# Sorted expert feed-forward: token numbers carried in the rows, tile results scattered to tokens at once, first tiles sorted by one-hot products

### What is the reference?

```python
def _L2_ffn_ref(x, W1, b1, W2, b2, Wr, br):
    routing_probs = softmax(x @ Wr + br)
    indices = argmax(routing_probs, axis=-1)
    out = zeros_like(x)
    for i in range(8):
        mask = (indices == i).astype(x.dtype)[..., None]
        xi = x * mask
        h = relu(xi @ W1[i] + b1[i])          # 128 -> 512
        out = out + (h @ W2[i] + b2[i])       # 512 -> 128
    return out
...
x = layernorm(x + _L2_attn_ref(x, ...))       # linear attention, two blocks earlier
x = layernorm(x + _L2_xattn_ref(ctx, x, ...))
x = layernorm(x + _L2_ffn_ref(x, ...))
```

### What was edited?

The table of bias rows moves out of `l2_switch` into a new class `ExpertRows`, whose parts run inside `l2_linear_attention` (its four POOL steps on the rest constants stand at the seventh of ten turns of POOL's loop). In `l2_switch` the rows of x are widened by four words, the first of which holds the token's number; an empty slot holds a number past all tokens. Each finished tile is scattered by these numbers to `y_rows` as soon as it is evicted, and three plain loads fetch the result in token order. The first four tiles are not read back from DRAM: VectorE makes one-hot blocks of slots from the places, and 16 fp32r products with x in two parts give the sorted, transposed rows directly. The other groups still come through DRAM, group 1 first. The rounding of the next blocks' weights moves into the tile loop.

```diff
+class ExpertRows:
+    N_B1, N = E * FC, E * FC + E
+    ROUNDS = ((0, 16, 4), (16, 32, 0), (32, 40, 4))
...
+    def tensor(self, pe):
+        k, S = self.k, self.S
+        W2 = k.group["L2w2"]
+        pe.wait_ge(S["b1_parts"], 1)
+        self.turn(pe, 0)
+        self.turn(pe, 1)
+        k.have(pe, "L2w1", "L2w2")
+        pe.wait_ge(S["others_b1"], 1)
+        pe.wait_ge(S["rows"], 1)
+        for e in range(E):
+            for f in range(FC):
+                ins = pe.matmul(k.psum[:, 6, 0:E], W2[:, (e * FC + f) * P:(e * FC + f + 1) * P], self.others[:, e, f * E:(f + 1) * E],
+                                start=(e == 0 and f == 0), stop=(e == E - 1 and f == FC - 1))
+        ins.then_inc(S["rest_ps"], 1)
+        pe.wait_ge(S["rest_parts"], 1)
+        self.turn(pe, 2)
+        pe.wait_ge(S["rows"], 3)
...
+    def split_rest(self, pool):
+        S, out, left = self.S, self.parts[:, self.N_B1:self.N, :], self.left[:, self.N_B1:self.N]
+        pool.wait_ge(S["rest"], 1)
+        pool.tensor_copy(out[:, :, 0], self.rest[:, :]).then_inc(S["rest_high"], 1)
...
 def l2_linear_attention(k, io):
...
+                pe.wait_ge(S["qk"], 2)
+                table.tensor(pe)
...
+                table.scalar(act)
...
+                k.have(pool, "vec")
+                table.split_b1(pool)
                 pool_layernorm(k, pool, S, st, L)
...
                 for i in range(2 * NT + 2):
                     m = i - 2
+                    if i == 2 * NT - 2:
+                        table.split_rest(pool)
...
 def l2_switch(k, io, ternary):
...
+    UNITS = ((0, 0, NT), (1, 0, NT // 2), (1, NT // 2, NT))
+    ROW = D + 4
+    sorted_x = nc.dram_tensor("switch_sorted_x", [TILES * P, ROW], F32, kind="Internal").ap()
+    y_rows = nc.dram_tensor("switch_y_rows", [(NB + TILES) * P, D], F32, kind="Internal").ap()
...
-                for g in range(LOADS):
+                for g in (1, 0, 2, 3):
...
-                for n in range(TILES):
-                    sp.wait_ge(S["y_sb"], n + 1)
-                    sp.dma_start(sorted_y[n * P:(n + 1) * P, :], ys[:, n, :]).then_inc(S["stored"], 16)
+                sp.wait_ge(S["scattered"], 16 * TILES)
+                for u, (j, a, b) in enumerate(UNITS):
+                    first = (NT * j + a) * P
+                    sp.dma_start(y[j][:, a:b, :], y_rows[first:first + (b - a) * P, :].rearrange("(t p) n -> p t n", p=P)
+                                 ).then_inc(S[f"fetched{u}"], 16)
...
-                pe.wait_ge(S["picked_b1"], 1)
-                for e in range(E):
-                    for f in range(FC):
-                        ins = pe.matmul(bank(5)[:, 0:E], W2[:, (e * FC + f) * P:(e * FC + f + 1) * P], others[:, e, f, :],
-                                        start=(e == 0 and f == 0), stop=(e == E - 1 and f == FC - 1))
-                ins.then_inc(S["rest_ps"], 1)
...
+                for b in range(NB):
+                    pe.wait_ge(S["onto"], b + 1)
+                    for a in range(2):
+                        ins = pe.matmul(bank(6), x_part[a][:, b, :], onto[:, b, :],
+                                        start=(b == 0 and a == 0), stop=(b == NB - 1 and a == 1))
+                ins.then_inc(S["xT_ps"], 1)
...
-                turn_x(0)
                 for n in range(TILES + 2):
-                    if n % GROUP == 1 and n // GROUP + 1 < LOADS:
+                    if n % GROUP == 2 and n // GROUP + 1 < LOADS:
                         turn_x(n // GROUP + 1)
...
+                dve.wait_ge(S["iota"], 1)
+                for b in range(NB):
+                    dve.tensor_scalar(onto[:, b, :], iota[:, :], place[:, b:b + 1], None, ALU.is_equal).then_inc(S["onto"], 1)
...
-                            in_=X[i // NT][:, i % NT, :], in_offset=None).then_inc(S["placed"], 16)
-                pool.wait_ge(S["stored"], 16 * TILES)
-                for i in range(NB):
-                    pool.indirect_dma_start(out=y[i // NT][:, i % NT, :], out_offset=None, in_=sorted_y,
-                                            in_offset=bass.IndirectOffsetOnAxis(ap=slot[:, i:i + 1], axis=0)
-                                            ).then_inc(S[f"got{i // NT}"], 16)
-                tail.gpsimd(pool)
+                                            in_=x_rows[:, i, :], in_offset=None).then_inc(S["placed"], 16)
+                for n in range(TILES):
+                    if n % GROUP == 0:
+                        pool.wait_ge(S[f"x{n // GROUP}"], 16)
+                    pool.wait_ge(S["y_sb"], n + 1)
+                    pool.indirect_dma_start(out=y_rows, out_offset=bass.IndirectOffsetOnAxis(ap=Xs[:, n, D:D + 1].bitcast(I32), axis=0),
+                                            in_=ys[:, n, :], in_offset=None).then_inc(S["scattered"], 16)
```

More of the change, by code:

```diff
@@ L1941, in _, with __init__, scalar, take @@
                 tail.gpsimd(pool)
+class ExpertRows:
+    N_B1, N = E * FC, E * FC + E
+    ROUNDS = ((0, 16, 4), (16, 32, 0), (32, 40, 4))
+    def __init__(self, k, S):
+        self.k, self.S = k, S
+        k.expert_rows = self.rows = k.group["L1"][:, :].bitcast(BF16)[0:3, 0:self.N * P]
+        at = self.N * P // 2
+        self.others = k.tmp("others_b1", [P, E, FC * E + 1])
+        self.relu_b1, self.b2 = k.tmp("relu_b1", [P, E * FC]), k.tmp("b2_sum", [P, 1])
+        self.b2_copy = k.tmp("b2_copy", [P, E])
+        self.rest, self.left = k.tmp("rest", [P, E]), k.tmp("left", [P, self.N])
+        self.parts = k.tmp("row_parts", [P, self.N, 3], BF16)
+    def scalar(self, act):
+        k, S, w = self.k, self.S, self.k.w
+        act.activation(self.relu_b1[:, :], w["b1"], ACT.Relu).then_inc(S["relu_b1"], 1)
+        act.activation(self.b2_copy[:, :], w["b2"], ACT.Copy, accum_out=self.b2[:, :]).then_inc(S["b2_sum"], 1)
+        act.wait_ge(S["relu_b1"], 1)
+        every = self.others[:, :, 0:FC * E].rearrange("p e (f i) -> p e f i", f=FC)
+        act.activation(every, rep(self.relu_b1[:, :].rearrange("p (e f) -> p e f", f=FC), 3, E), ACT.Copy).then_inc(S["others"], 1)
+        act.wait_ge(S["others"], 1)
+        flat = self.others[:, :, :].rearrange("p e n -> p (e n)")[:, 0:E * (FC * E + 1)]
+        own = flat.rearrange("p (e n) -> p e n", e=E)[:, :, 0:FC * E].rearrange("p e (f i) -> p e f i", f=FC)
+        for e in range(E):
+            ins = act.activation(own[:, e, :, e], self.relu_b1[:, e * FC:(e + 1) * FC], ACT.Copy, scale=0.0)
+        ins.then_inc(S["others_b1"], 1)
+        self.take(act, 0)
+        self.take(act, 1)
+        act.wait_ge(S["rest_ps"], 1)
+        act.wait_ge(S["b2_sum"], 1)
+        act.activation(self.rest[:, :], k.psum[:, 6, 0:E], ACT.Identity, bias=self.b2[:, :], scale=1.0).then_inc(S["rest"], 1)
+        self.take(act, 2)
+    def take(self, act, n):
+        first, last, bank = self.ROUNDS[n]
+        act.wait_ge(self.S["rows_ps"], n + 1)
+        act.activation(self.rows[:, first * P:last * P].rearrange("p (b n) -> p b n", n=4 * P),
+                       self.k.psum[0:3, bank:bank + (last - first) // 4, :], ACT.Copy).then_inc(self.S["rows"], 1)
+    def turn(self, pe, n):
+        first, last, bank = self.ROUNDS[n]
+        for q in range(first, last):
+            at = q - first
+            ins = pe.matmul(self.k.psum[0:3, bank + at // 4, (at % 4) * P:(at % 4 + 1) * P], self.parts[:, q, :],
+                            self.k.ident16[:, :], start=True, stop=True)
+        ins.then_inc(self.S["rows_ps"], 1)
+    def tensor(self, pe):
[7 more added lines that the diff above has]
+        pe.wait_ge(S["rows"], 1)
+        for e in range(E):
+            for f in range(FC):
[5 more added lines that the diff above has]
+        pe.wait_ge(S["rows"], 3)
+    def split_b1(self, pool):
+        S, out, left, src = self.S, self.parts[:, 0:self.N_B1, :], self.left[:, 0:self.N_B1], self.k.w["b1"]
+        pool.tensor_copy(out[:, :, 0], src).then_inc(S["b1_high"], 1)
+        pool.wait_ge(S["b1_high"], 1)
+        pool.tensor_tensor(left, src, out[:, :, 0], ALU.subtract).then_inc(S["b1_rest"], 1)
+        pool.wait_ge(S["b1_rest"], 1)
+        pool.tensor_copy(out[:, :, 1], left).then_inc(S["b1_mid"], 1)
+        pool.wait_ge(S["b1_mid"], 1)
+        pool.tensor_tensor(out[:, :, 2], left, out[:, :, 1], ALU.subtract).then_inc(S["b1_parts"], 1)
+    def split_rest(self, pool):
+        S, out, left = self.S, self.parts[:, self.N_B1:self.N, :], self.left[:, self.N_B1:self.N]
+        pool.wait_ge(S["rest"], 1)
+        pool.tensor_copy(out[:, :, 0], self.rest[:, :]).then_inc(S["rest_high"], 1)
+        pool.wait_ge(S["rest_high"], 1)
+        pool.tensor_tensor(left, self.rest[:, :], out[:, :, 0], ALU.subtract).then_inc(S["rest_left"], 1)
+        pool.wait_ge(S["rest_left"], 1)
+        pool.tensor_copy(out[:, :, 1], left).then_inc(S["rest_mid"], 1)
+        pool.wait_ge(S["rest_mid"], 1)
+        pool.tensor_tensor(out[:, :, 2], left, out[:, :, 1], ALU.subtract).then_inc(S["rest_parts"], 1)
@@ L1953, in l2_linear_attention @@
```

(122 more changed lines are left out.)

26 lines of the change are left out of this document (8 added, 18 removed).

### Where does the old version spend its time?

How to read it: one execution, slowest core, us unless ns; L and a number is a source line. 1 busy time by engine, 2 the same in 40 slices (tenths; PEclk the granted TensorE clock), 3 DMA queues, 4 the chain that set the end, 5 groups by cost and what they waited for, 6 DMA issues and landing times. The chain is left out here.

```text
span 979.2 us, 11729 instructions; the slowest of 8 cores (967.0 to 979.2 us)
## 1 busy us (share of the span) xinstructions
PE 716.1 (73%) x3804; PEld 485.3 (50%) x3804; DVE 552.2 (56%) x1622; ACT 351.4 (36%) x936; POOL 308.6 (32%) x351
## 2 busy tenths in 40 slices
PE   4579999689685779997599401747978496289792
PEld 2345544278464755553489301525867264247441
DVE  1867667445498968874540598375443121673334
ACT  2237666353250228774023210315420222125332
POOL 1454344220355325542270277140002301401020
PEclk8679999989777969999599655858995599589665
DMA  8100000000000015000000400000001201000000
GB/s 223 60 0 2 1 1 1 1 1 1 0 1 1 1 53 174 1 1 0 1 1 1 169 2 0 1 0 1 1 1 41 63 19 30 14 1 2 1 0 5
DMA packets 13279, 21.47 MB, mean 22 GB/s; under 512 B 2500, under 2 KB 11460, under 8 KB 12324
## 3 DMA queue, kind: packets, MB, share of 16 engines
q1 hardware_dynamic: 12708, 19.68, 6.6%
q0 software_dynamic: 512, 1.05, 0.3%
HBM read 18.10 MB, written 2.62 MB: 21 GB/s over the span
## 5 line engine op out<-in xcount | busy, mean ns | idle before, releaser
L294 POOL TENSOR_TENSOR stats<-stats,minus_half 128x4 f32<-128x4 f32 (+2 forms) x47 | 45.3, 980 | 289.1 <-DVE stats L268 212.1
L1037 POOL TENSOR_TENSOR in_L2w<-in_L2w,inv 128x308 f32<-128x308 f32 x72 | 50.3, 699 | 83.3 <-DVE inv L1009 80.9
L1000 DVE TENSOR_REDUCE nmax<-psum 128x4 f32<-128x308 f32 x72 | 34.0, 473 | 43.0 <-PE psum L852 29.4
L852 PE MATMUL psum<-kblock,qT 128*128 128x308 f32 x144 | 55.1, 469 | 4.1 <-ACT in_L2w L939 1.6
L1712 POOL TENSOR_TENSOR prob<-prob,inv 128x385 f32<-128x385 f32 (+1 forms) x48 | 41.8, 872 | 45.2 <-DVE inv L1692 45.1
L892 PE MATMUL psum<-in_L2w,placed_values 128*32 128x512 f32 (+3 forms) x120 | 53.3, 566 | 0.6 <-ACT in_L2w L955 0.6
L955 ACT ACTIVATE in_L2w<-psum 128x384 f32<-128x384 f32 x72 | 35.7, 500 | 40.3 <-PE psum L865 40.1
L354 PE MATMUL psum<-in_const,X 128*128 128x128 f32 x64 | 16.9, 434 | 44.3 <-DVE X L391 44.3
L1585 PE MATMUL psum<-QK,XT 128*128 128x385 f32 (+1 forms) x96 | 42.4, 533 | 1.8 <-POOL prob L1706 1.3
L1127 PE MATMUL psum<-h_parts,signs 128*128 128x512 f32 x160 | 40.1, 405 | 0.7 <-ACT XT L434 0.7
L1609 PE MATMUL psum<-pT,in_L2w 128*128 128x512 f32 (+1 forms) x80 | 40.5, 593 | 0.0
(11 more groups left out here) (554 smaller groups left out, 1978.5 us busy)
## 6 DMA issues: line engine op xcount, KB each, us to landing
in_L2w<-in_L2w_dram SPq DMA_DIRECT2D x2, 2048.0 KB, 12.4
in_L1wi<-in_L1wi_dram SPq DMA_DIRECT2D x1, 2048.0 KB, 9.5
in_L1wo<-in_L1wo_dram SPq DMA_DIRECT2D x1, 2048.0 KB, 15.9
in_L<-in_L_dram SPq DMA_DIRECT2D x1, 1988.0 KB, 11.4
in_L<-in_L_dram SPq DMA_DIRECT2D x1, 1280.0 KB, 19.4
in_L<-in_L_dram SPq DMA_DIRECT2D x1, 1028.0 KB, 13.6
X<-in_x_dram SPq DMA_DIRECT2D x4, 256.0 KB, 4.9
switch_sorted_x<-sorted_x SPq DMA_DIRECT2D x1, 960.0 KB, 5.1
```

What stands on the lines that cost most here:

```text
L294: pool.tensor_tensor(st[j][0:n_rows, 0:tiles, 9], st[j][0:n_rows, 0:tiles, 8], k.half[0:n_rows, 0:tiles], ALU.pow).then_inc(S["ln_rs"], 1)
L852: ins = pe.matmul(bank(u % 4)[:, 0:SC], qT[j][:, t * P:(t + 1) * P], kblock[j][:, HG * hg:HG * hg + HG, :].rearrange("p h n -> p (h n)"), ...
L1000: dve.tensor_reduce(nmax[:, u % R, :], bank(u % 4)[:, 0:SC].rearrange("p (h n) -> p h n", n=CTX), AX.X, ALU.max, negate=True).then_inc(S[" ...
L1037: pool.tensor_tensor(prob[:, u % R, :, :], prob[:, u % R, :, :], rep(inv[:, u % R, :], 2, CTX), ALU.mult).then_inc(S["norm"], 1)
```

### What were the times without the change?

| | before |
|---|---|
| median of 3 runs | 981.66 us (981.15 to 1021.86) |
| profiled execution, its own time / span | 981.02 / 979.2 us |
| busy share PE / DVE / ACT / POOL | 73% / 56% / 36% / 32% |
| `l2_switch` in the span | about 736.9 to 846.3 us |
| granted TensorE clock, 735.9 to 774.3 / 774.3 to 812.0 us | 0.50 / 0.91 |
| one indirect gather, median from issue to landing | 2.5 us |
| one plain load of 256 KB of the sorted rows, median from issue to landing | 3.8 us |
| one step of the four-step split of 128x8 into bf16 parts on POOL | 0.20 to 0.21 us |

### Faster or slower?

Faster: a run takes 2.3% less time than it did.

| | before | after |
|---|---|---|
| median | 981.40 us (4 runs) | 957.75 us (956.94 to 959.15, 4 runs) |
| ratio | | 0.9765, 95% interval 0.9745 to 0.9784 |
| profiled execution, its own time / span | 981.02 / 979.2 us | 958.44 / 956.4 us |
| cores, span | 967.0 to 979.2 us | 951.6 to 956.4 us |
| granted TensorE clock, mean over a core | 0.819 to 0.831 | 0.832 to 0.836 |

One of the four runs of before (1021.86 us) was disturbed and is not in the ratio.

The account below looks back on a forecast made before the run. The prediction held the kernel bound by a serial chain where the change acts, not by an engine's work. 14.5 us (third tile) + 7 (end) - 1.5 (POOL steps) = 20 us, hence 961.7 us, range 955 to 970.

Parts of the forecast that it names:

- a sum of 20 us: Whole kernel: 14.5 us from the earlier third tile plus 7 at the block's end, less 1.5 in linear attention.
- The count no longer stands behind 64 products of another purpose: Expert block's head: VectorE waits 10.65 us for 64 W2 products on TensorE; moving them brings slots about 10 us earlier.
- about 10: Expert block's head: slots come about 10 us earlier, and so do group 1's sorted rows, before any slowing of DMAs.
- the estimated 0.4 us: Between the slot operations: two expert-map operations now there give back an estimated 0.4 us.
- In linear attention they cost nothing: Linear attention: the moved products should be free, as TensorE waits 44.15 us there for POOL and VectorE's loop.
- The price of VectorE's work beside the indirect DMAs: Expert block's head: eight one-hot writes may slow indirect DMAs, putting group 1's rows at 765 to 767 instead of 764.
- The third tile: Expert block: its start moves from 782.28 to about 767 to 768, 14.5 us earlier.
- keep its pace: Expert block's tile loop: behind the third tile the remaining loop runs at its pace of before.
- The shorter end: Expert block's end: scatter 2.5, load 3.8, three-unit normalisation 8 make about 14.5 us instead of 21.4, 7 less.
- POOL's four steps in linear attention: Linear attention's POOL-bound loop: four steps of 0.2 us with their waits cost 1.5 us more.
- The way in which it would have ended slower: Tile loop: scatters taking POOL some 4.5 us each, 15 from 765, outlast it by over 20: about 985 us; chance 0.04.

### Why was the prediction right, and where it was short?

The main cause: the expert block is one serial chain of choices, DMAs and tiles, and the change takes 22.8 us out of it (109.1 to 86.3 us, median of eight cores), in three places. The rows come back from DRAM 10.05 us earlier, mainly because the count of the tokens no longer waits for other work; the tiles behind them take 6.1 us less, since two of them are worked on during the wait and the full clock comes earlier (an estimated 1.7 us of it); and the end is 6.7 us shorter; 10.05 + 6.1 + 6.7 is 22.85. Forecast were 961.7 us and a sum of 20 us; measured were 957.75 us, a ratio of 0.9765 (0.9745 to 0.9784).

- The count no longer stands behind 64 products of another purpose: right, and the largest part. Slots came 9.85 us earlier against "about 10", the two expert-map operations between them taking the estimated 0.4 us back. With such products put back alone, the block grew by 9.35 us, the time to 967.1 us, and the slots came at 20.3 us after the router's first product, where they came at 19.85 before. In linear attention they cost nothing: TensorE still idles there for 14.2 us.
- The price of VectorE's work beside the indirect DMAs was put too high. I took 1 to 3 us for the eight one-hot writes (VectorE's making of the one-hot blocks), from one indirect DMA that had lasted 2.03 us before. But that one ran beside other work, two steps of the weights' rounding (core 6 of before):

```profile
759.59 0.96 DVE L3136 TENSOR_SCALAR in_L1wi<-in_L1wi 128x1536 f32<-128x1536 f32 x1
760.58 0.96 DVE L3138 TENSOR_SCALAR tern<-in_L1wi 128x1536 bf16<-128x1536 f32 x1
```

  The change moves these steps into the tile loop. Beside the one-hot writes the first DMA lasted 1.25 to 1.45 us, and on the four cores whose second one also ran beside them, that one lasted 1.14 to 1.17. With the one-hot path left out they lasted 1.25 and 0.96 us on every core. So the writes cost some 0.3 us, and the rounding that went away had cost 0.6 (two DMAs of 1.11 and 1.43 us on four cores) to 1.1 us. The rows came 10.05 us earlier, with nothing lost behind the slots. The Trainium skill, SBUF — State Buffer, section "Who interferes with whom", says that a tensor-scalar operation of VectorE in a two-port mode can lock GpSimd out for the length of the instruction. The DMA of 2.03 us, 1.07 us longer than its neighbours beside steps of 0.96 us, fits such a lock; beside the one-hot writes, of some 0.41 us each, no DMA of the kernel after became more than 0.2 us longer (once 0.5, in the kernel with the gathers). In which mode VectorE ran, no run shows.
- The third tile was forecast 14.5 us earlier and came 17.5 us earlier (44.8 to 27.3 us after the router's first product): the term was mis-sized by the contention that did not come. But the loop behind it did not keep its pace, as I had said: from that tile to the last eviction it is 44.1 us where it was 42.7. Before, the clock rose to 1.00 (2.4 GHz) at 44.1 us after the router's first product on every core, just ahead of the third tile. Core 6 of before (router's first product at 737.16), from its first rows on:

```profile
774.36:781.20 6.84, 5.96 (x13) 2.53 (x13) 1.38 (x2) 0.60 (x1) 0.00 (x0) 0.50 0.21 60
781.40:786.00 4.60, 4.60 (x24) 2.62 (x23) 1.38 (x2) 1.47 (x3) 0.00 (x0) 1.00 0.00 0
```

  Each line is one stretch (from:to, length; busy time of PE, PEld, DVE, ACT and POOL; granted clock; DMA share, GB/s). After, TensorE has the one-hot products, and the clock is 1.00 from 16.7 us on. Tiles 0 and 1 are worked on, TensorE stands still until the rows come, and at 26.9 us, on every core, the clock falls to 0.50 (1.2 GHz). Core 0 (router's first product at 735.07):

```profile
753.10:757.60 4.50, 3.40 (x10) 1.20 (x10) 1.09 (x4) 1.20 (x2) 3.52 (x4) 1.00 0.16 54
757.60:761.10 3.50, 0.00 (x0) 0.00 (x0) 0.36 (x1) 0.00 (x0) 0.00 (x0) 1.00 0.28 56
761.10:764.10 3.00, 1.19 (x5) 1.19 (x6) 0.04 (x1) 0.00 (x0) 0.00 (x0) 0.65 0.90 211
764.10:768.10 4.00, 4.00 (x12) 2.06 (x12) 1.35 (x2) 0.60 (x1) 0.00 (x0) 0.50 0.23 65
```

  Core 4 (router's first product at 734.23):

```profile
760.17:761.15 0.98, 0.98 (x6) 0.69 (x6) 0.28 (x1) 0.00 (x0) 0.00 (x0) 1.00 1.16 300
761.15:764.50 3.35, 3.35 (x12) 2.04 (x11) 1.10 (x2) 0.60 (x1) 0.00 (x0) 0.50 0.24 71
764.60:768.00 3.40, 3.40 (x21) 2.11 (x20) 0.69 (x1) 0.87 (x2) 0.96 (x1) 1.00 0.06 19
```

  On core 4 the rows came at 26.0 us and the four turns still had the full clock (0.66 us); on core 0 they came at 27.8 and the turns took 1.12 us. The third tile ran at half clock on both. The clock was back at 30.3 us on seven cores and at 33.75 us on core 0, whose last eviction came 3.1 us later than core 4's: 1.9 us by its later rows and 1.2 us by its longer stretch at half clock. Net of this the last eviction is 16.1 us earlier instead of 14.5; the two misses, 3 us and 1.4 us, ran against each other. With the one-hot path alone taken out, the block grew by 4.9 us and the time was 961.48 us.
- The shorter end was forecast as 7 us and measured as 6.7, and its terms hold: on core 0 it is 5.9 us from the last eviction to the first addition, against 6.3 for one scatter and one load, and 8.35 us from there to the end of the XT copies, against 8. The forecast did not say which part of the change brings what. With the results stored and gathered as before and the normalisation left in three units, the end is 18.95 us, against 14.9 after and 21.6 before: 4.0 us are the transport, 2.65 the new form of the normalisation, which takes each unit's statistics as it comes and has only two tiles in the last.
- POOL's four steps in linear attention were to cost 1.5 us. They cost 0.95 in its loop, and 0.8 came back before the next block. On the slowest cores 0.4 of that lies between the two additions behind the loop (1.26 us instead of 1.68) and 0.2 in the first products of the feed-forward behind them. In both stretches the clock rose to 1.00 earlier: 5.2 us after the first turn instead of 6.2, and 2.2 us after the first of those products instead of 2.7. This return was not forecast, and no run tests what caused it. With it the sum is 16.1 + 6.7 - 0.1 = 22.7 us instead of 20.
- The way in which it would have ended slower, 4.5 us for each tile's scatter, did not come: each took 0.95 to 1.11 us on all cores, some 3 us apart, and POOL waited for ScalarE's evictions.

The parts lean on each other. Without the one-hot path the rows come 11.2 us earlier than before (25.45 against 36.65 us); with it 10.05, of which difference some 0.8 us are its preparations and the rest the zero fill (the DMA that clears the sorted rows before the scatter). Putting the products back gives up only 9.35 us: with them the first scatter follows the slots by 1.1 us on every core, without a wait for the fill, where it is 1.45 us after (median), and VectorE waits for the products whether the preparations held it up or not. The move of the rounding was never undone alone, so its share of the 10.05 us is read from the lengths of the DMAs and not shown by a run.

### What carries over to other kernels?

In a chain of small dependent steps, look first for work of another purpose ahead of a step in an in-order queue; moving it to a stretch in which the engine waits anyway is worth the wait that it caused, here 9.4 to 9.9 us for products of 13.8 us. Work that fills a DMA wait has to be charged with its own preparations, and what it does to TensorE's clock counts both ways: here the full clock came earlier with the filler, and after TensorE had stood still behind it the clock fell again for some 3.4 us. A price read off one slow instruction belongs to what ran beside it: ask whether that neighbour is still there after the change. Once the chain is shorter, look again at what was hidden behind it: here it was the zero fill.

### What did the runs show that was not expected?

The fill of 990 KB that clears the sorted rows, written in runs of 528 bytes, took 5.3 to 10.0 us, in the same kernel text and from core to core. Cores 0 and 1, 2 and 3, 4 and 5, 6 and 7 go together: in the kernel after, whose pairs start 0.1 to 2.2 us apart, it was 10.0 and 9.7, 8.5 and 8.5, 7.5 and 7.6, 9.5 and 9.7. With the 64 products put back ahead of the count, the pairs 0/1, 2/3 and 4/5 were over 4 us apart and took 5.4 to 5.8 us, while the pair 6/7, 0.3 us apart, took 9.2 and 9.2. That fits two cores of a pair sharing the way to DRAM, but no run was made to test it, and the times of two cores are compared here by counting each from the start of its own span. In runs of 512 bytes before it was 4.8 to 5.7 us, with pairs 2.0 us apart or more; in runs of 7,920 bytes 3.8 to 4.3, one pair being 1.7 us apart. The Trainium skill, HBM Reference, section "Specifications (TRN2)", says that the two cores of a domain share its bandwidth, and gives about 358 GB/s for each with both streaming. The traces fit a sharing but do not show what is shared, and the rates are far below that figure: 990 KB in 10.0 us is about 100 GB/s, in writes of 528 bytes each.
